# A new attention stage in a fused attention and mixture-of-experts kernel: K and Q once per batch, restacked through DRAM, the shift moved by DMA

## The chip, the cores and the metric

One core of a Trainium2 chip runs the whole kernel in one launch. The metric is device microseconds of that core. One execution of the kernel was also recorded by the profiler; all rows below come from it.

## The reference, cut to what matters

```python
x = x + attn(layernorm(x))              # x: (8, 512, 128), 16 heads of 8
#   Q, K, V = proj(Wq, bq), proj(Wk, bk), proj(Wv, bv)
#   scores = einsum('bhqd,bhkd->bhqk', Q, K) / sqrt(8); attn = softmax(scores)
#   out = einsum('bhqk,bhkd->bhqd', attn, V) @ Wo.T + bo
x = x + ffn(layernorm(x))
#   logits = x @ Wr.T + br; the two best of 8 experts per token, weights by softmax
#   h = relu(x @ W1[e].T + b1[e]); o = h @ W2[e].T + b2[e]; weighted sum over the two
#   layernorm(x + sum) * gamma + beta
```

Everything is float32. All biases are non-zero, gamma is not one.

## The kernel before

The kernel has two parts. `attention` goes over the 8 batches of 512 tokens; `experts` then takes the tokens, sorted by expert, in lots of 256.

**The attention** is a sequence of numbered beats T. A beat works on one key or query tile of 128 rows for a quad of four heads; four beats are a quad (512 keys for four heads), 16 beats a batch, 128 beats in all. Every engine runs the same list of beats in its own program (`beat`, driven by `beats`), and semaphores join them. The middle of the list is a hardware loop over batches, the start and the end are written out.

In a beat T, PE issues (function `beat` of the tensor block) the scores of heads 0 to 3 (`scores`, L873, into `s_psum`, three banks) and, five beats late, the transposed scores (`scores_t`, L888, into `st_psum`, two banks), in the order s0 st0 s1 st1 s2, then `turn` and `side`, then st2 s3 st3, then `values` for the beat seven back (L983: eight instructions, four heads on four column strips of the array). DVE takes the maximum of each head's scores (L669, negated, into `mneg`); after four beats PE turns `mneg` (L904) and DVE adds it to `qs` (L691), so that the transposed scores come out with the maximum subtracted. ACT exponentiates each bank of `st_psum` into `pt` (L530); a transposed score waits until the exponential two before it has emptied its bank, and the values wait for the four exponentials of their beat. The values are copied (`pvs`, L522), turned (L915) and normalised by DVE (L698, L700).

Around this lie side tasks, at most one per beat, given by `side_task`: XT (the transposed normalised x), K and Q for one quad (`split3`, L835 to L837: three passes on fp32r high and low parts), V for half a batch (the same), OT, O, X2T. They all use the one bank `side_psum`; ACT or DVE takes each away (`side_done`). The turns, logits (L925) and counts (L933) use another bank, `turn_psum`. The layout of `qs` and `ks` stacks for each head three groups of 8 rows (high and low parts) and a row for the shift in 32 partitions; here the weights `wh`, `wl` are stacked beforehand, so that the product comes out stacked.

Routing follows in the later beats of each batch: statistics at T offset 34, norm on POOL (35), `xrow` on ACT (36, L576), X2T (37), logits (39), the best two (40, 41), `load` (42), counts (43), places on POOL (44), eight indirect sends of rows to DRAM on POOL (46, L489). The expert weights W1 and W2 are turned by PE in beats -8 to 3 (L1008, `weights_bank`), in the banks of the scores; SP loads them right after the first batch of x and the small weights.

**The experts**: for each lot PE turns the tokens (L1314), computes h in three passes (L1326 to L1328), ACT applies three of four relus (L1210) and DVE the fourth (L1252), PE computes y for two halves (L1337), DVE adds b2 (L1259) and scales (`res`, L1263). POOL copies the goal rows (`goal_now`, L1154), does a fence (L1159) and sends each half with an indirect DMA (L1160); DVE's next `res` of the same half waits until that DMA has landed. A last pass adds both results, the residual and the norm.

Of the kernel before, what the change touches and what calls it, by code (L numbers as in the profile page):

```python
# [26 lines left out]
ds = bass.ds  # L27
# [24 lines left out]
SCORE_ROWS = 3 * HD  # L52
SHIFT_ROW = SCORE_ROWS
ST_LAG = 5
PV_LAG = 7
FIRST_BEAT = -11
LAST_BEAT = GROUPS * (B - 1) + 46
LOOP_FROM = 37
LOOPS = 5
SIDES = 14  # L60
HIGHS = 10
PLACE_STEPS = 1 + TILES + 5
S_BANKS = 3
ST_BANKS = 2
PT_SLOTS = 4


def s_bank(k):

    k %= 4 * GROUPS  # L70
    return 1 if k == 4 * GROUPS - 1 else k % S_BANKS


def s_bank_last_user(k):

    j = k - 1
    while s_bank(j) != s_bank(k):
        j -= 1
    return j


def side_task(T):

    if T % 8 == 0:
        kind, of, n = "V", T // 8, QUADS * B // 2
    elif T % 4 == 2:
        kind, of, n = "K", (T + 6) // 4, QUADS * B
    elif T % 4 == 3:
        kind, of, n = "Q", (T + 5) // 4, QUADS * B
    elif T % GROUPS == 9:  # L90
        kind, of, n = "XT", (T + 7) // GROUPS, B
    elif T % GROUPS == 13:
        kind, of, n = "OT", (T - 29) // GROUPS, B
    elif T % GROUPS == 1:
        kind, of, n = "O", (T - 33) // GROUPS, B
    elif T % GROUPS == 5:
        kind, of, n = "X2T", (T - 37) // GROUPS, B
    else:
        return None
    return (kind, of) if 0 <= of < n else None  # L100
# [3 lines left out]
for _T in range(FIRST_BEAT, LAST_BEAT + 1):  # L104
    if side_task(_T):
        SIDE[side_task(_T)] = len(SIDE)


class Beat:


    def __init__(self, T, turn=0):
        self.T, self.turn = T, turn

    def scores(self):
        return self.T if 0 <= self.T < GROUPS * B else None

    def st(self):
        n = self.T - ST_LAG
        return n if 0 <= n < GROUPS * B else None  # L120

    def pv(self):
        n = self.T - PV_LAG
        return n if 0 <= n < GROUPS * B else None

    def tiles(self, b, j=0, count=TILES):

        at = TILES * b + j
        return slice(at, at + count) if isinstance(self.turn, int) else ds(self.turn * TILES + at, count)

    def every(self, period, offset, count):

        n, r = divmod(self.T - offset, period)
        return n if r == 0 and 0 <= n < count else None

    def wait(self, eng, sem, count, per_batch):

        if isinstance(self.turn, int):
            if count > 0:
                eng.wait_ge(sem, count)  # L140
        else:
            eng.wait_ge(sem, self.turn * per_batch + count)


def expert_weights(t):

    if not isinstance(t.turn, int):
        return ()
    if -E <= t.T < 0:
        return (t.T + E,)  # L150
    if 0 <= t.T < E // 2:
        return (E + 2 * t.T, E + 2 * t.T + 1)
    return ()


def beats(eng, body):

    for T in range(FIRST_BEAT, LOOP_FROM):
        body(Beat(T))
    with eng.Fori(0, LOOPS) as turn:  # L160
        for T in range(LOOP_FROM, LOOP_FROM + GROUPS):
            body(Beat(T, turn))
    for T in range(LOOP_FROM + GROUPS * LOOPS, LAST_BEAT + 1):
        body(Beat(T))
# [31 lines left out]
class Kept:  # L196
# [7 lines left out]
    def count_turns(self, name, eng, table_ready):  # L204
# [3 lines left out]
                            for e in range(E)]  # L208


def attention(nc, x, Wq, bq, Wk, bk, Wv, bv, Wo, bo, Wr, br, W1, b1, W2, beta, kept, sent):
# [1152 lines left out]
```

## Time and profile before

| | us |
|---|---|
| median of three runs | 816.7 (807.27 to 828.5) |
| the profiled execution, whole | 814.83 |
| its span, first to last instruction | 813.1 |
| busy in the span: PE / DVE / ACT / POOL | 675.2 / 569.4 / 463.8 / 266.4 |
| weight loads of PE (overlap its products) | 397.8 |

The attention's beats run from about 34 to 555 us, its last routing to about 605, the experts' lots to 765, and the final pass to the end. An instruction's row gives its line in the kernel, the engine, the tile that it writes and those that it reads, the shape (partitions x elements) and how many are merged (xN). The ends of PE's instructions are modelled; its starts are recorded. Idle time in front of an instruction stands in brackets with what ended it.

### The profile page before, as it was taken

To read this page: it belongs to the slowest core of one execution; us is meant where nothing else is said; L and a number is where in the kernel's file an instruction comes from. 1 tells how busy PE (TensorE), PEld (TensorE's weight loads), DVE (VectorE), ACT (ScalarE), POOL (GpSimd) and SP (SyncE) were. 2 spreads that over 40 slices of the span, in tenths; PEclk is the share of its full clock that TensorE was granted. 3 is DMA by queue.
4 is the path that set the end of the run, shared out by engine and by line. 5 is a ranking of instruction groups with operands and counts; after the bars stand their busy time and mean duration, and the time that the engine had idled before them with its cause. 6 is when DMAs were issued, how large, how long until landed. Compare 5 with 4: busy or idle time off the path is not lost. (4 is left out here: it accounts for less than half of the span.)

```text
span 813.1 us, 15512 instructions
## 1 busy us (share of the span) xinstructions
PE 675.2 (83%) x4154; PEld 397.8 (49%) x4154; DVE 569.4 (70%) x1415; ACT 463.8 (57%) x922; POOL 266.4 (33%) x534
## 2 busy tenths in 40 slices
PE   5899999999999999999999999995109899889300
PEld 4654344445455454444444444333109888788300
DVE  4486679999999999999999998812104455455383
ACT  2345568778778778778778777652103333333142
POOL 4001001002222222222222320414534666666485
PEclk9995589999999999999999999956558999999855
DMA  7300000000000000000000000000032212212352
GB/s 243 85 0 1 0 1 1 1 1 2 5 25 0 7 20 0 10 17 0 7 19 0 10 17 2 18 10 14 17 105 65 62 60 60 65 53 60 107 158 77
DMA packets 36747, 28.54 MB, mean 35 GB/s; under 512 B 3761, under 2 KB 32480, under 8 KB 36714
## 3 DMA queue, kind: packets, MB, share of 16 engines
q1 hardware_dynamic: 30922, 18.48, 8.1%
q0 software_dynamic: 4416, 8.53, 3.0%
q10 hardware_dynamic: 1376, 1.13, 0.5%
q8 instruction: 15, 0.25, 0.1%
q14 instruction: 18, 0.15, 0.1%
HBM read 16.43 MB, written 12.22 MB: 35 GB/s over the span
## 5 line engine op out<-in xcount | busy, mean ns | idle before, releaser
L669 DVE TENSOR_REDUCE mneg<-s_psum 128x1 f32<-128x512 f32 x512 | 326.6, 682 | 55.7 <-PE s_psum L873 52.8
L530 ACT ACTIVATE pt<-st_psum 128x512 f32<-128x512 f32 x512 | 278.6, 598 | 107.6 <-PE st_psum L888 103.8
L888 PE MATMUL st_psum<-qs,ks 32*128 32x512 f32 x512 | 167.6, 454 | 7.5 <-ACT pt L530 5.8
L873 PE MATMUL s_psum<-ks,qs 32*128 32x512 f32 x512 | 161.5, 523 | 3.0 <-DVE w1l L753 1.5
L983 PE MATMUL pv_psum<-pt,vst 128*32 128x512 f32 x1024 | 148.1, 653 | 0.0
L873 PEld LDWEIGHTS s_psum<-ks,qs 32*128 32x128 f32 x512 | 66.9, 192 | 120.3 <-DVE mneg L669 91.4
L888 PEld LDWEIGHTS st_psum<-qs,ks 32*128 32x128 f32 x512 | 77.3, 195 | 61.5 <-ACT pt L530 47.4
L1210 ACT ACTIVATE hid<-h_psum,b1c 128x256 f32<-128x256 f32 x108 | 43.5, 471 | 88.2 <-PE h_psum L1328 88.2
L1337 PE MATMUL y_psum<-w2t,hid 128*128 128x128 f32 x576 | 80.4, 284 | 14.5 <-DVE hid L1252 14.4
L1160 POOL DMA_INDIRECT results<-res,goal_now x72 | 71.5, 994 | 38.8 <-issue 38.8
L1337 PEld LDWEIGHTS y_psum<-w2t,hid 128*128 128x128 f32 x576 | 70.9, 194 | 21.0 <-DVE hid L1252 21.0
L489 POOL DMA_INDIRECT sent<-xrow,placeu x64 | 62.3, 973 | 18.4 <-issue 18.4
L1263 DVE TENSOR_SCALAR res<-ysum,goals 128x128 f32<-128x128 f32 x72 | 25.9, 360 | 57.7 <-DMA results<-res,goal_now 49.9
L540 ACT ACTIVATE hm<-side_psum,bmask,bcol 128x512 fp32r<-128x512 f32 x64 | 49.9, 779 | 26.5 <-PE side_psum L837 24.0
L378 POOL TENSOR_TENSOR vareps<-moments,eps 128x4 f32<-128x4 f32 x8 | 1.6, 201 | 145.3 <-DVE moments L615 145.3
L1326 PE MATMUL h_psum<-xh,w1h 128*128 128x256 f32 x144 | 44.2, 307 | 1.2 <-DVE xl L1235 1.2
L983 PEld LDWEIGHTS pv_psum<-pt,vst 128*32 128x32 f32 x1024 | 20.7, 111 | 43.1 <-issue 42.7
L1328 PE MATMUL h_psum<-xh,w1l 128*128 128x256 f32 x144 | 41.1, 285 | 0.0
L1327 PE MATMUL h_psum<-xl,w1h 128*128 128x256 f32 x144 | 41.0, 284 | 0.0
L460 POOL TENSOR_TENSOR vareps<-moments,eps 128x4 f32<-128x4 f32 x8 | 1.6, 199 | 118.0 <-DVE moments L767 118.0
L835 PE MATMUL side_psum<-xth,wh 128*128 128x512 f32 x64 | 34.5, 539 | 2.1 <-DVE ks L715 1.6
L1314 PE MATMUL x_psum<-ident,lot 128*128 128x128 f32 x74 | 14.8, 283 | 24.5 <-DMA lot<-sent 24.5
(192 smaller groups left out, 1012.7 us busy)
## 6 DMA issues: line engine op xcount, KB each, us to landing
lot<-sent SPq DMA_DIRECT2D x37, 132.0 KB
got<-results SPq DMA_DIRECT2D x16, 256.0 KB, 3.2
xres<-in_L_attn_x_dram SPq DMA_DIRECT2D x8, 256.0 KB, 6.8
pt<-in_L_ffn_W_dram SPq DMA_DIRECT2D x1, 2048.0 KB, 14.4
out_dram<-got SPq DMA_DIRECT2D x8, 256.0 KB, 2.3
results<-res,goal_now POOLq DMA_INDIRECT x72
sent<-xrow,placeu POOLq DMA_INDIRECT x64, 2.3
sent<-tail ACTq DMA_DIRECT2D x4, 132.0 KB, 4.1
```

The costliest lines, as they stand in the source:

```text
L489: nc.gpsimd.indirect_dma_start(out=sent, out_offset=bass.IndirectOffsetOnAxis(ap=placeu[:, j, k:k + 1], axis=0), in_=xrow[:, k, j, :], in_ ...
L530: nc.scalar.activation(pt[:, n % PT_SLOTS, g, :], st_psum[:, k % ST_BANKS, :], ACT.Exp, scale=SCALE).then_inc(exp_done, 1)
L540: nc.scalar.activation(hm[:], side_psum[:, 0, :], ACT.Identity, bias=bmask[:, QUADS * w + c:QUADS * w + c + 1], scale=bcol[:, col:col + 1] ...
L669: nc.vector.tensor_reduce(mneg[:, (n // 4) % 2, n % 4, 32 * g + SHIFT_ROW:32 * g + SHIFT_ROW + 1], s_psum[:, s_bank(k), :], AX_X, ALU.max, ...
L873: mm(s_psum[:, s_bank(k), :], qs[r, q % QUADS, P * (n % 4):P * (n % 4) + P], ks[r, q % QUADS, :], start=True, stop=True).then_inc(s_made, 1)
L888: mm(st_psum[:, k % ST_BANKS, :], ks[r, q % QUADS, P * (n % 4):P * (n % 4) + P], qs[r, q % QUADS, :], start=True, stop=True).then_inc(st_m ...
L983: ins = mm(pv_psum[32 * g:32 * g + 32, 0, :], vst[:, n % 4, 4 * (q % QUADS) + g, :], pt[:, n % PT_SLOTS, g, :], start=(n % 4 == 0), stop=( ...
L1160: nc.gpsimd.indirect_dma_start(out=results, out_offset=bass.IndirectOffsetOnAxis(ap=goal_now[:, h:h + 1], axis=0), in_=res[:, h, :], in_of ...
L1210: nc.scalar.activation(hid[:, f, :], h_psum[:, f, 0:SLOTS], ACT.Relu, bias=b1c[:, FC * e + f:FC * e + f + 1]).then_inc(relu_act, 1)
L1326: mm(dst, w1h[:, k, :], xh[:], start=True, stop=False)
L1328: mm(dst, w1l[:, k, :], xh[:], start=False, stop=True).then_inc(h_made, 1)
L1337: ins = mm(y_psum[:, h, 0:D], hid[:, f, P * h:P * h + P], w2t[:, FC * e + f, :], start=(f == 0), stop=(f == FC - 1))
```

## The change

`attention` is rewritten; small parts of `experts` change.

- The hardware loop and the `Beat` class go; all 158 beats are written out for every engine. The lags grow from 5 to 6 (transposed scores) and from 7 to 8 beats (values).
- K and Q are computed once per batch as one plain fp32 product each (`wt`, `xt`), split by ACT (`high`) and DVE (`low`), stored to DRAM (`parts`) and loaded back by 24 DMAs of SP, head by head, into the stacked layout of `qs` and `ks`, which now have two sets. V and O are plain fp32 products too, one each per batch.
- The scores have four banks. PE's order is s0 s1 st0 st1, early side tasks, s2 s3 st2 st3, values, late side tasks (LOGITS, COUNTS). DVE takes one maximum of two heads (two banks) per instruction.
- The shift: `mneg` is 16 columns per quad, PE turns it in one transpose, ACT copies 16 rows (`shift_rows`), and four DMAs of SP write them into the shift rows of `qs`.
- `turn_psum` is gone: SHIFT, TURN, LOGITS, COUNTS and B1 are side tasks in the one bank `side_psum`, in one order (`SIDE`).
- The V copy moves from DVE to ACT; the high parts of XT and OT go.
- The expert weights are turned in beats 2 to 5, four blocks each, in the banks of `st_psum`; SP issues their loads after the first batch's K and Q have been reloaded.
- Routing offsets: statistics 28, norm 29, `xrow` 30, X2T 31, logits 32, counts 36, places 37, sends 39.
- In the experts ACT applies all four relus, and DVE writes `goal_now` ahead of `res`; POOL keeps the fence and the send.

```diff
-ST_LAG = 5
-PV_LAG = 7
-S_BANKS = 3
+ST_LAG = 6
+PV_LAG = 8
+S_BANKS = 4
...
+def early_tasks(T):
+    if (q := per_quad(T, 4)) is not None:
+        yield "SHIFT", q
+    if (q := per_quad(T, 13)) is not None:
+        yield "TURN", q
+    for kind, offset in (("XT", -14), ("K", -13), ("Q", -10), ("V", -2), ("OT", 26), ("O", 27), ("X2T", 31)):
+        if (b := once(T, offset)) is not None:
+            yield kind, b
...
+def late_tasks(T):
+    for kind, offset in (("LOGITS", 32), ("COUNTS", 36)):
...
+            def load_parts(w, b):
+                z = b % 2
+                sp.wait_ge(parts_stored[w], 32 * (b + 1))
...
+                for r, part in enumerate(((0, 0, 1), (0, 1, 0))[w]):
+                    for g in range(4):
+                        at = 32 * g + HD * r
+                        sp.dma_start(dst[at:at + HD, z].bitcast(F32), by_head[z, w, g, part]).then_inc(kq_in[z], 16)
...
+            def beat(T):                                   # SP
+                if (q := per_quad(T, 4)) is not None:
+                    sp.wait_ge(side_done, SIDE["SHIFT", q] + 1)
...
+                    for j in range(TILES):
+                        sp.dma_start(qs[SHIFT_ROW:P:32, z, c, P * j:P * j + P].bitcast(F32),
+                                     shift_rows[4 * j:4 * j + 4, q % 2, :].bitcast(F32)).then_inc(shift_in, 16)
+                if (b := once(T, -13)) is not None:
+                    store_parts(0, b)
+                if (b := once(T, -10)) is not None:
+                    load_parts(0, b)
+                    store_parts(1, b)
+                if (b := once(T, -8)) is not None:
+                    load_parts(1, b)
+                if T == -8:
+                    sp.dma_start(xres[:, TILES:2 * TILES, :], x_tiles[:, 1]).then_inc(x1_loaded, 16)
+                    sp.dma_start(w1raw, W1.rearrange("e (c p) d -> p (e c) d", p=P)).then_inc(w1_loaded, 16)
...
+                    if g == 2:                             # ACT, after the third exponential
+                        for kind, of in early_tasks(T):
+                            take_side(kind, of)
...
-                nc.vector.tensor_reduce(mneg[:, (n // 4) % 2, n % 4, 32 * g + SHIFT_ROW:32 * g + SHIFT_ROW + 1],
-                                        s_psum[:, s_bank(k), :], AX_X, ALU.max, negate=True).then_inc(max_done, 1)
+                nc.vector.tensor_reduce(mneg[:, (n // 4) % 2, at:at + 2], s_psum[:, k % S_BANKS:k % S_BANKS + 2, :],
+                                        AX_X, ALU.max, negate=True).then_inc(max_done, 2)
...
+                maxima(T, 0)                               # DVE
+                if (b := once(T, 33)) is not None:
+                    dve.wait_ge(side_made, SIDE["LOGITS", b] + 1)
...
+                maxima(T, 1)
+                for kind, of in early_tasks(T):
+                    take_early(kind, of)
...
+            def side(kind, of):                            # PE
+                i = SIDE[kind, of]
+                if i > 0:
+                    pe.wait_ge(side_done, i)
...
+                elif kind in ("K", "Q"):
+                    ins = mm(bank, wt[:, "KQ".index(kind), :], xt[:], start=True, stop=True)
...
+            def beat(T):                                   # PE
+                scores(T, 0)
+                scores(T, 1)
+                scores_t(T, 0)
+                scores_t(T, 1)
+                for kind, of in early_tasks(T):
+                    side(kind, of)
+                scores(T, 2)
+                scores(T, 3)
+                scores_t(T, 2)
+                scores_t(T, 3)
+                values(T)
+                for kind, of in late_tasks(T):
+                    side(kind, of)
...
-                        nc.gpsimd.tensor_tensor(goal_now[:, h:h + 1], goals[:, u & (GOALS - 1), h, 0:1],
-                                                zero2[:, 0:1], ALU.add).then_inc(goals_now, 1)
...
+                        dve.wait_ge(fenced, u * HALVES + h + 1)
+                        nc.vector.tensor_copy(goal_now[:, h:h + 1], goals[:, u & (GOALS - 1), h, 0:1])\
+                            .then_inc(y_done, 1)
```

## Rows read from the trace of the kernel before

**Rows 1.** The page's slices: clock granted to TensorE, tenths, 40 equal slices.

```profile
PEclk9995589999999999999999999956558999999855
```

**Rows 2.** Windows: length, busy us (xinstructions) per engine, clock, DMA share, GB/s; second: L983 alone.

```profile
240.00:320.00 80.00, 78.50 (x494) 38.84 (x494) 74.69 (x173) 65.32 (x127) 21.13 (x43) 1.00 0.02 7
...
197.06:376.91 179.85, 51.14 (x385) 7.55 (x385) 1.00 0.03 9
```

**Rows 3.** Groups by line: busy us, mean ns of one, idle before and its releasers.

```profile
L835 PE MATMUL side_psum<-xth,wh 128*128 128x512 f32 x64 | 34.5, 539 | 2.1 <-DVE ks L715 1.6 <-DVE xtl L722 0.5
...
L590 ACT CAST w1h<-s_psum 128x512 fp32r<-128x512 f32 x8 | 4.7, 586 | 8.1 <-PE s_psum L1008 7.8
```

**Rows 4.** Timeline of PE, one light beat: start us, us, engine, line, tiles.

```profile
512.10 1.06 PE L983 MATMUL pv_psum<-pt,vst 128*32 128x512 f32 x8
513.09 0.58 PE L873 MATMUL s_psum<-ks,qs 32*128 32x512 f32 x3
513.43 0.40 PE L888 MATMUL st_psum<-qs,ks 32*128 32x512 f32 x2
513.76 0.66 PE L904 MATMUL turn_psum<-ident,mneg 128*128 128x128 f32 x4
...
515.00 0.49 PE L888 MATMUL st_psum<-qs,ks 32*128 32x512 f32 x1
515.42 1.06 PE L983 MATMUL pv_psum<-pt,vst 128*32 128x512 f32 x8
```

**Rows 5.** Timeline of ACT and of DVE in the same beat.

```profile
513.86 2.27 ACT L530 ACTIVATE pt<-st_psum 128x512 f32<-128x512 f32 x4 [1.04 <-PE st_psum L888]
...
513.62 1.29 DVE L669 TENSOR_REDUCE mneg<-s_psum 128x1 f32<-128x512 f32 x2 [0.38 <-PE s_psum L873]
```

**Rows 6.** Timeline of PE (logits) and ACT (xrow), near 310 us.

```profile
314.51 1.06 PE L925 MATMUL turn_psum<-wrt,xt 128*128 128x8 f32 x8
...
306.04 1.65 ACT L576 ACTIVATE xrow<-xres,shift,rstd 128x128 f32 x4
```

**Rows 7.** Timeline of SP and PE from the start; a DMA issue row (KB, us to landing).

```profile
1.32 0.49 SPq L354 DMA_DIRECT2D xn<-in_L_attn_Wk_dram  x1
...
5.39 0.86 SPq L360 DMA_DIRECT2D pt<-in_L_ffn_W_dram  x1
...
15.31 1.09 PE L1008 MATMUL s_psum<-ident,pt 128*128 128x128 f32 x4 [2.16 <-DMA pt<-in_L_ffn_W_dram]
...
33.96 0.80 PE L873 MATMUL s_psum<-ks,qs 32*128 32x512 f32 x3 [1.49 <-DVE w1l L753]
...
66.74 1.94 PE L983 MATMUL pv_psum<-pt,vst 128*32 128x512 f32 x8
...
xn<-in_L_attn_Wk_dram SPq DMA_DIRECT2D x1, 64.0 KB, 2.4
```

**Rows 8.** Timeline of PE, two value products at the lower clock.

```profile
85.31 1.94 PE L983 MATMUL pv_psum<-pt,vst 128*32 128x512 f32 x8
...
91.06 1.94 PE L983 MATMUL pv_psum<-pt,vst 128*32 128x512 f32 x8
```

**Rows 9.** Timeline of PE and POOL at the attention's end.

```profile
553.98 1.06 PE L983 MATMUL pv_psum<-pt,vst 128*32 128x512 f32 x8
...
573.09 0.21 POOL L460 TENSOR_TENSOR vareps<-moments,eps 128x4 f32<-128x4 f32 x1
```

**Rows 10.** Timeline of PE, POOL and DVE in the experts' lots.

```profile
652.19 0.36 PE L1326 MATMUL h_psum<-xh,w1h 128*128 128x256 f32 x1
...
656.03 0.37 PE L1326 MATMUL h_psum<-xh,w1h 128*128 128x256 f32 x1
...
655.32 0.99 POOL L1160 DMA_INDIRECT results<-res,goal_now  x1 [0.53 <-issue]
...
657.34 0.99 POOL L1160 DMA_INDIRECT results<-res,goal_now  x1 [0.53 <-issue]
...
657.88 0.50 DVE L1263 TENSOR_SCALAR res<-ysum,goals 128x128 f32<-128x128 f32 x1 [1.27 <-DMA results<-res,goal_now]
```

More of the change, by code:

```diff
@@ L82, in side_task @@
[L82 to L100, printed above, removed]
+KQ_LOADS = 2 * 3 * 4 + 1
@@ L103 @@
+def late_tasks(T):
+    for kind, offset in (("LOGITS", 32), ("COUNTS", 36)):
+        if (b := once(T, offset)) is not None:
+            yield kind, b
 SIDE = {}
 for _T in range(FIRST_BEAT, LAST_BEAT + 1):
[L105 to L142, printed above, removed]
@@ L145, in expert_weights @@
[L145 to L164, printed above, removed]
+    for _task in (*early_tasks(_T), *late_tasks(_T)):
+        SIDE[_task] = len(SIDE)
@@ L367, in _ @@
+            for T in range(FIRST_BEAT, LAST_BEAT + 1):
+                beat(T)
             sp.wait_ge(later_loaded, 16)
@@ L524, in beat @@
+            def beat(T):
+                if (q := per_quad(T, 12)) is not None:
+                    act.wait_ge(pv_made, 4 * q + 4)
+                    if q >= 1:
+                        act.wait_ge(side_made, SIDE["TURN", q - 1] + 1)
+                    nc.scalar.copy(pvs[:], pv_psum[:, 0, :]).then_inc(pv_copied, 1)
+                n = st_of(T)
                 for g in range(4):
@@ L553, in beat_and_gates @@
[L553 to L563 removed]
+                    if g == 1 and (b := once(T, 35)) is not None:
+                        act.wait_ge(gap_done, b + 1)
+                        nc.scalar.activation(gexp[:], gap[:], ACT.Exp).then_inc(gexp_done, 1)
@@ L768, in route @@
                     ins.then_inc(moments2_done, 1)
-                if (b := t.every(GROUPS, 39, B)) is not None:
-                    t.wait(dve, logits_made, b + 1, 1)
-                    nc.vector.tensor_tensor(
-                        logits[:], turn_psum[:, 0, 0:TILES * E].rearrange("p (j e) -> p j e", e=E),
-                        brb[:].unsqueeze(1).to_broadcast([P, TILES, E]), ALU.add).then_inc(logits_read, 1)
-                if t.every(GROUPS, 40, B) is not None:
+                if (b := once(T, 33)) is not None:
+                    dve.wait_ge(side_done, SIDE["LOGITS", b] + 1)
                     for j in range(TILES):
@@ L853, in _, with columns @@
-            nc.tensor.transpose(turn_psum[:, 0, 400:400 + E], wrraw, ident[0:E, 0:E])
-            for n in (2, 3):
-                ins = mm(turn_psum[:, 0, 128 * (n - 1):128 * n], ones[:], rows[:, n, :], start=True, stop=True)
-            ins.then_inc(cols_made, 1)
-            pe.wait_ge(w_ready, 1)
-            pe.wait_ge(cols_ready, 1)
-            def scores(t, g):
-                n = t.scores()
+            pe.wait_ge(w_ready, 1)
+            def columns():
+                pe.wait_ge(b_loaded, 96)
+                pe.wait_ge(consts_ready, 1)
+                pe.wait_ge(bvb_ready, 1)
+                mm(st_psum[:, 0, 384:384 + E], ones[:], brrow[:], start=True, stop=True)
+                nc.tensor.transpose(st_psum[:, 0, 400:400 + E], wrraw, ident[0:E, 0:E])
+                mm(st_psum[:, 0, 256:384], bvb, wt[:, 3, :], start=True, stop=False)
+                mm(st_psum[:, 0, 256:384], ones[:], borow, start=False, stop=True).then_inc(cols_made, 1)
@@ L1009, in beat @@
                     ins.then_inc(turned, 1)
-                if t.T == 2:
-                    pe.wait_ge(b1_loaded, 16)
-                    nc.tensor.transpose(turn_psum[:, 0, 0:E * FC], b1raw, ident[0:E * FC, 0:E * FC])\
-                        .then_inc(b1_turned, 1)
-            beats(pe, beat)
+            for T in range(FIRST_BEAT, LAST_BEAT + 1):
+                beat(T)
             kept.count_turns("tensor", pe, table_ready)
```

764 lines of the change are left out of this document (324 added, 440 removed).

## The prediction

> **What bounds the kernel now.** I read the clock row of the slices first [rows 1]: 5s near 60 to 100 us and again after 525. Then the window of 80 us [rows 2], which gives PE 98%, DVE 93%, ACT 82% and looks like a PE bound. The count of value products in a window is the better measure: eight per beat, 385 in 179.85 us, so 48 beats of 3.74 us, a batch of 16 beats in 59.8.
>
> Then the timeline, because a PE that is called busy is only modelled. The beat from 512.10 to 515.42 has neither K nor Q nor V in it, and takes 3.32 us [rows 4]. Its parts are a chain, not PE work: value products 0.99, scores to transposed scores 0.34, from there to the first exponential 0.43 [rows 5], two exponentials 1.1, the last transposed score 0.03 to 0.05 after them, the next value products 0.42 later: 3.32 in all. The two banks of st_psum make this chain: the third and fourth transposed score need the first two exponentials gone. So a beat has a floor of 3.32, and of the 59.8 us of a batch only 59.8 - 16 x 3.32 = 6.7 us is what a lighter PE or DVE can give back.
>
> **What the change takes away.** Three-pass K and Q per quad (the first of the passes alone 34.5 us [rows 3]) and V per half batch become three side products a batch, O likewise loses its passes; DVE loses the shift addition and most of the subtractions. Two single maxima take 1.29 us [rows 5]. If only the elements count, a pair takes about 1.1; if nothing is saved, 1.29; I take 1.2. Two pairs start 0.53 after their scores and end 2.9 after the beat's first score, inside 3.32. The chain has the same links in the new order (s0 s1 st0 st1, side work, s2 s3 st2 st3, values), and the fourth bank of the scores is no link of it. All 6.7 us could go, if what is added hides.
>
> **What the new batch adds to the floor.** Side work starts 0.67 after the first score [rows 4] and is free until the fourth transposed score may go (0.34 + 0.43 + 1.1 + 0.04 = 1.91, less 0.34 for s2 and s3): 0.91 us. Four transposes take 0.4 (from 0.66, less what overlaps). A plain fp32 product of 512 columns is about 0.45 per instruction (eight on four column strips in 0.99 [rows 4]), two make K or Q, with the change of shape 1.0: +0.1 each. V or O is eight short ones, like the eight of the logits in 1.06 [rows 6]: +0.24 each with the change of shape. Together +0.7; bounds nothing and three times that.
>
> LOGITS and COUNTS come behind the value products, on the chain: 1.06 [rows 6], and half of it for four instructions. Both now share the one side bank with TURN of the next beat, since turn_psum is gone and PE waits there for side_done of the task before. DVE reads them only behind the first pair maximum (0.53 + 1.2 + 0.2 = 1.95 into that beat), so TURN starts at 2.0, the last transposed scores at 2.75 and the values at 3.17 where 2.33 is normal: +0.84, twice a batch. Behind PE's wait stand the beat's last scores, for which DVE and then ACT wait.
>
> ACT has three heavy beats in a row. In the fifteenth of the batch's cycle it takes the V copy (a copy is 0.59 [rows 3]) ahead of the fourth exponential and then xrow, 1.65 us [rows 6]; the next beat's first exponential starts 1.3 us late. That beat carries the xt2 copy and two more of 512 columns (1.5 us in all), and the one after it begins with the pvs copy: its first exponential is 1.26 late, and LOGITS still comes behind its values. So +1.3, then +1.26 + 1.06.
>
> Sum of a batch: 53.1 + 0.7 + 3.6 + 0.5 + 1.7 = 59.6, against 59.8. Over seven batches -2; bounds -35 (all hidden but LOGITS, COUNTS and a little) and +10 (the products three times as dear).
>
> **Shift by DMA.** ACT's copy of 16 rows ends 2.8 us into its beat; four issues, at 0.49 or less [rows 7], bring it to at most 4.8, the landing (2.4 for 64 KB [rows 7], the nearest row) to at most 7.2. The transposed score that waits starts 2 x 3.32 + 0.34 = 7.0 after. With issues of half the price, since they carry four rows and not 128, it lands at 6.2, so I take nothing; late by 1 us in each of 32 quads it costs 32 us. Nothing excludes this but that arithmetic.
>
> **The start.** Today the first scores are at 33.96 and the first value products at 66.74 [rows 7]. After: the transposed x is ready at about 12 us (the first weights land before 5, the norm and its copy follow as today), the bias columns hold PE to 13, K takes 1.8 at half clock, its two parts are ready at 16.6, stored and landed at 20, twelve issues of some 0.4 [rows 7] end at 24.8; Q's store stands behind them in SP's queue and lands at 28, twelve more issues end at 33 and land at 35.5: scores at 35.5. W1 and W2 are issued only behind these; today W1 takes from 5.39 to 15.31 [rows 7], so it lands near 43.5, and PE stands at beat 2 in front of it, with all later scores behind. Sixteen blocks of weights follow, eight at about 1.35 us (transposes 1.09 [rows 7], a copy, a subtraction like a maximum, two banks), eight at 1.1, and the maxima of four beats between: first transposed scores near 68, first values 76.5. That is +10; bounds 0 (transfers in half the time, which ends PE's stand) and +18 (issues at 0.49 and a landing more).
>
> **The tail.** The last values start at 553.98; POOL is then held by the eight sends of batch 6 and starts the last norm at 573.09, 19.1 later [rows 9]. With the routing six to seven beats earlier those sends end about 9.5 us after the last values, and the last batch's own transposes, output product and statistics need 8.5. So -9.5, less 2 for a beat more of lag: -7.5, bounds -11 and 0.
>
> **The experts.** POOL sends every 2.02 us and is full: send 0.99, 0.53 ahead of it [rows 10], fence and goal_now. Without goal_now it needs 1.75, 3.5 a lot. But PE's lot takes 3.84 where two sends take 4.04, and the round trip of one half (655.32 to DVE's next res at 657.88, 2.56, then res, fence, issue [rows 10]) is already about 4.0 and gets DVE's small copy ahead of res. Moving the fourth relu to ACT frees PE from DVE's wait. I take 36 lots x 0.17 = -6; bounds -14 (PE's pace, and the lots that are longer today) and +6 (0.16 for the copy in each).
>
> **Sum.** 814.8 (the profiled execution, 1.9 under the median of the three runs) + 10 - 2 - 7.5 - 6 = 809.
>
> **Rivals.** The side work hides after all: ACT's copies and the shared bank cost nothing, batches take 55, the experts follow PE: +10 - 33 - 7.5 - 12 gives 772, with half of the batches' gain 789. For it speaks that ACT idles 1.04 us in a light beat [rows 5]; against it that the three heavy beats lie together.
>
> A plain engine bound: the beat falls to ACT's own 3.0 us (82% of 3.74 [rows 2]). 128 x 0.74 = 95 less, about 720 with the rest. The 3.32 of a beat without K, Q and V speaks against it.
>
> The clock falls. At the lower level (0.5 in the clock row [rows 1]) a beat took 5.75 [rows 8]. Today it fell when transposed scores ran without value products (near 58) and when the scores ended (near 526); after the change K, Q and V no longer fill PE, and the two slow beats of a batch hold two beats' products in 10 us. If it stays low for two more beats in each of seven batches, 14 x 2 = 28, so 837, slower; it decides from about 1.8 beats a batch on. The Trainium skill ("TensorE: Matmul & The Clock Gate", section "HAM oscillation — how this bites in real kernels") says that a PE whose bursts are broken by waits is put back to half rate again and again. By that rule 837 would be the forecast; the trace agrees for the two falls named and not for the light beats near 512, which ran at full clock.
>
> The shift is late: 1 us a quad, 841, slower.
>
> **Chances.** Little changed (797 to 828) 0.42, where 2% is about what a measurement of this kernel can tell; hidden side work 0.27; plain bound 0.05; clock 0.15; late shift or a start beyond its bound 0.11. So faster 0.32, same 0.42, slower 0.26. The likeliest is 809, on its own 797 to 828. The range 775 to 840 leaves out the plain bound, the end of the hidden case and about half of the two slow ones.
>
> **What would show it.** Right: light beats still at 3.32; in two beats of each batch the transposed scores late behind ACT; TURN behind LOGITS waiting for DVE; first values near 76; the last norm 9 to 10 us behind the last values. Wrong: light beats under 3.2 (the chain is no floor), transposed scores waiting for the shift's DMA, a clock of 0.5 in the middle of the attention, or sends closer than 1.9 us.

## The result, and the profile after

The changed kernel takes 921.0 us (median of ten runs, 899.96 to 937.59) where the kernel before takes 815.6: ratio 1.116, interval 1.108 to 1.124. It is slower by 11.6%, outside the predicted range of 775 to 840. The profiled execution took 923.5 us, its span 921.7. The ratio is that of the fast runs alone (899.96 to 913.20 us for the changed kernel, at a mean granted clock of 0.757 to 0.772), and the profiled run is a slower one (0.750), so the differences below add up to about 15 us more than fast runs show.

Where the 108.6 us between the two spans lie, from the starts of instructions in both traces:

| stretch | before | after | difference | predicted |
|---|---|---|---|---|
| start to first value products | 66.74 | 89.63 | +22.9 | +10 |
| first to last value products (128 beats) | 487.24 | 587.93 | +100.7 | -2 |
| last values to last norm on POOL | 19.11 | 9.18 | -9.9 | -7.5 |
| that norm to the first send of the experts | 42.95 | 42.27 | -0.7 | |
| first to last send of the experts | 147.47 | 142.39 | -5.1 | -6 |
| last send to the end | 49.6 | 50.3 | +0.7 | |

Two rows carry the whole loss, and the others win a little back. The first view is the page: the clock row of the slices, and the groups that answer to [rows 3] and to the score lines (busy us, mean ns of one, idle before and its releasers).

```profile
PEclk9999586575886785695596697558555799999955
...
L634 DVE TENSOR_REDUCE mneg<-s_psum 128x2 f32<-128x1024 f32 x256 | 309.3, 1222 | 216.3 <-PE s_psum L799 212.9
L541 ACT ACTIVATE pt<-st_psum 128x512 f32<-128x512 f32 x512 | 285.8, 596 | 237.5 <-PE st_psum L815 233.1
L815 PE MATMUL st_psum<-qs,ks 32*128 32x512 f32 x512 | 175.1, 538 | 16.3 <-ACT pt L541 15.3
L799 PE MATMUL s_psum<-ks,qs 32*128 32x512 f32 x512 | 153.5, 635 | 30.1 <-DMA qs<-ks 27.1
```

Before, the clock row had one dip near 60 to 100 us and one after 525 [rows 1]. Now 5s and 6s run through the whole attention. The pair maximum takes 1.22 us. DVE and ACT have become engines that wait (213 and 233 us for PE), and PE itself waits for little that is named: 27.1 us for the DMA into `qs`, once, at the start, 15 us for exponentials, 13 for `xrow`, and 13 in the TURNs behind LOGITS and COUNTS.

The second view is a table by stretch of one steady batch, from the first values of tile 0 to those of the next batch; the last line is its value products alone (length, busy us (xinstructions) of PE, its weight loads, DVE, ACT and POOL, then clock, DMA share, GB/s).

```profile
390.99:466.15 75.16, 71.07 (x321) 27.90 (x320) 46.76 (x83) 44.64 (x90) 16.17 (x32) 0.70 0.23 44
384.90:415.70 30.80, 28.84 (x174) 12.51 (x170) 24.61 (x36) 22.84 (x46) 9.58 (x13) 1.00 0.40 73
415.70:460.10 44.40, 42.19 (x152) 15.33 (x150) 22.14 (x46) 21.75 (x44) 6.68 (x18) 0.50 0.11 23
...
390.99:466.15 75.16, 23.66 (x128) 2.87 (x128) 0.70 0.23 44
```

All 128 value instructions of a batch are there, in 75.2 us and not 59.8 [rows 2]. Of this batch 44.4 us run at the lower level of the clock; from the first to the last values of the attention the mean clock is 0.69, where it was 0.93 before. The beats of this batch, worked out from the starts of the values in the timeline (T modulo 16 of the beat that ends with them; h: half clock, m: mixed):

```
T     9    10   11   12   13   14   15   0    1    2    3    4    5    6    7    8
us    3.33 3.33 3.48 3.32 3.33 3.43 4.72 4.98 8.17 5.21 6.17 4.98 7.39 6.17 3.84 3.33
clock 1    1    1    1    1    1    1    h    h    h    h    h    h    h    m    1
```

The light beats of this batch are at 3.32 to 3.33, as [rows 4] had them, and at the full clock. It falls at the end of the beat of 4.72. The timeline of PE there:

```profile
411.21 1.06 PE L873 MATMUL pv_psum<-pt,vst 128*32 128x512 f32 x8
412.20 0.49 PE L799 MATMUL s_psum<-ks,qs 32*128 32x512 f32 x2
412.54 0.90 PE L815 MATMUL st_psum<-qs,ks 32*128 32x512 f32 x2
414.55 0.63 PE L848 MATMUL side_psum<-ident,xrow 128*128 128x128 f32 x4 [1.11 <-ACT xrow L565]
415.10 0.50 PE L799 MATMUL s_psum<-ks,qs 32*128 32x512 f32 x2
415.44 0.55 PE L815 MATMUL st_psum<-qs,ks 32*128 32x512 f32 x2
415.93 1.94 PE L873 MATMUL pv_psum<-pt,vst 128*32 128x512 f32 x8
...
426.89 1.12 PE L829 MATMUL side_psum<-ident,pvs 128*128 128x128 f32 x4 [1.09 <-DVE logits L677]
```

PE stands 1.11 us for `xrow`; the values of the same beat take 1.94, the price of the lower level in [rows 8]. Six of the clock's falls in the attention come right behind this wait; five others come without it. The last line is the TURN that waits for DVE's reading of LOGITS.

The start, which answers to [rows 7], in SP's timeline (start us, us, queue, line, tiles, xissues):

```profile
18.94 0.36 SPq L319 DMA_DIRECT2D parts<-high  x1
19.34 0.43 SPq L320 DMA_DIRECT2D parts<-low  x1
21.68 4.09 SPq L333 DMA_DIRECT2D ks<-parts  x12
25.81 0.34 SPq L319 DMA_DIRECT2D parts<-high  x1
26.20 0.43 SPq L320 DMA_DIRECT2D parts<-low  x1
36.10 4.06 SPq L333 DMA_DIRECT2D qs<-parts  x12
```

and PE's answer to it:

```profile
51.80 0.80 PE L799 MATMUL s_psum<-ks,qs 32*128 32x512 f32 x4 [27.12 <-DMA qs<-ks]
```

The twelve issues of K took 4.09 us, but Q's store behind them landed only just before 36.1, and Q's loads, issued by 40.2, were in at 51.8. The DMA share (the last column but one) in a stretch with K's loads and some of Q's store, and in one with Q's loads alone:

```profile
27.50:34.50 7.00, 0.00 (x0) 0.00 (x0) 0.00 (x0) 0.00 (x0) 0.00 (x0) 1.00 0.57 91
37.00:41.00 4.00, 0.00 (x0) 0.00 (x0) 0.00 (x0) 0.00 (x0) 0.00 (x0) 1.00 0.52 78
```

The share is 0.57 and 0.52 of the 16 DMA engines, with a queue full of work: it looks as if a load of 8 partitions does not spread over all of them.

The end, which answers to [rows 9] and [rows 10]: the last norm, 9.18 us behind the last values at 677.56, and the last sends, on POOL.

```profile
686.74 0.20 POOL L456 TENSOR_TENSOR vareps<-moments,eps 128x4 f32<-128x4 f32 x1 [1.33 <-DVE moments L714]
...
867.63 0.99 POOL L1045 DMA_INDIRECT results<-res,goal_now  x1 [0.53 <-issue]
...
869.55 0.99 POOL L1045 DMA_INDIRECT results<-res,goal_now  x1 [0.53 <-issue]
...
871.40 0.99 POOL L1045 DMA_INDIRECT results<-res,goal_now  x1 [0.53 <-issue]
```

### The profile page after: what moved, and what is told of

It is laid out like the page before. It is cut to its first block and busy times, and to the rows that moved or that the text cites. A ratio compares the mean times of both kernels' runs of the same rounds, so it can differ in the third digit from the quotient of the medians.

```text
span 921.7 us, 13267 instructions
## 1 busy us (share of the span) xinstructions
PE 738.5 (80%) x3718; PEld 370.3 (40%) x3718; DVE 481.8 (52%) x1065; ACT 452.9 (49%) x943; POOL 256.2 (28%) x461
## 5 line engine op out<-in xcount | busy, mean ns | idle before, releaser
L634 DVE TENSOR_REDUCE mneg<-s_psum 128x2 f32<-128x1024 f32 x256 | 309.3, 1222 | 216.3 <-PE s_psum L799 212.9
L873 PE MATMUL pv_psum<-pt,vst 128*32 128x512 f32 x1024 | 195.6, 850 | 0.0
L815 PE MATMUL st_psum<-qs,ks 32*128 32x512 f32 x512 | 175.1, 538 | 16.3 <-ACT pt L541 15.3
L799 PE MATMUL s_psum<-ks,qs 32*128 32x512 f32 x512 | 153.5, 635 | 30.1 <-DMA qs<-ks 27.1
L799 PEld LDWEIGHTS s_psum<-ks,qs 32*128 32x128 f32 x512 | 56.6, 230 | 202.6 <-DVE mneg L634 114.6
L815 PEld LDWEIGHTS st_psum<-qs,ks 32*128 32x128 f32 x512 | 85.3, 246 | 63.6 <-ACT pt L541 57.4
L1095 ACT ACTIVATE hid<-h_psum,b1c 128x256 f32<-128x256 f32 x144 | 56.9, 473 | 67.3 <-PE h_psum L1211 67.3
L1218 PE MATMUL y_psum<-w2t,hid 128*128 128x128 f32 x576 | 70.8, 276 | 0.0
L1144 DVE COPY goal_now<-goals 128x1 uint32 x72 | 11.1, 154 | 62.9 <-DMA results<-res,goal_now 55.4
L829 PE MATMUL side_psum<-ident,pvs 128*128 128x128 f32 x128 | 29.2, 370 | 14.1 <-DVE counts L682 6.7
```

The costliest lines, as they stand in the source:

```text
L634: nc.vector.tensor_reduce(mneg[:, (n // 4) % 2, at:at + 2], s_psum[:, k % S_BANKS:k % S_BANKS + 2, :], AX_X, ALU.max, negate=True).then_in ...
L799: mm(s_psum[:, k % S_BANKS, :], qs[r, b % 2, c, P * (n % 4):P * (n % 4) + P], ks[r, b % 2, c, :], start=True, stop=True).then_inc(s_made, 1)
L815: mm(st_psum[:, k % ST_BANKS, :], ks[r, b % 2, c, P * (n % 4):P * (n % 4) + P], qs[r, b % 2, c, :], start=True, stop=True).then_inc(st_mad ...
L873: ins = mm(pv_psum[32 * g:32 * g + 32, 0, :], vst[:, b % 2, n % 4, 4 * (q % QUADS) + g, :], pt[:, n % PT_SLOTS, g, :], start=(n % 4 == 0), ...
L1095: nc.scalar.activation(hid[:, f, :], h_psum[:, f, 0:SLOTS], ACT.Relu, bias=b1c[:, FC * e + f:FC * e + f + 1]).then_inc(relu_act, 1)
L1218: ins = mm(y_psum[:, h, 0:D], hid[:, f, P * h:P * h + P], w2t[:, FC * e + f, :], start=(f == 0), stop=(f == FC - 1))
```

## The experiments

Theory A: the clock falls where PE stands for about a microsecond with little work around it; the new schedule made such places, and the products that were taken away had covered them. Theory B: a batch has too few products of the full array, wherever they lie. Where no ratio is given, a time is that of one run, beside one of the kernel before; the changed kernel itself spreads from 900 to 938 us, so the next four are told apart by their traces alone.

### One product in front of one wait, and one wait taken away

`e1_fill`, PE, in the side task X2T:

```diff
                 elif kind == "X2T":
+                    mm(bank, wt[:, 0, :], xt[:], start=True, stop=True)
                     pe.wait_ge(xn2_done, of + 1)
```

> One plain fp32 product of 512 columns (about 0.9 us at full clock) is put in front of PE's wait for xrow in the X2T beat; nothing else changes, and its result is overwritten. Theory A (the clock falls because PE stands idle 1.1 us in this one beat): the fall at the X2T beat goes, but PE then meets the LOGITS beat, where TURN waits for DVE, and the clock falls there, one to two beats later; the time stays within 15 us of 923. Theory B (the batch as a whole has too few products of the full array): one product more changes nothing, the clock falls in the X2T beat as before, 923 to 930.

915.3 us, clock 0.77. The fall in the X2T beat is gone, and the clock now falls two beats later, at 338.7 in this batch, in the beat where LOGITS holds TURN (the last line is the stretch that follows):

```profile
335.63 0.99 PE L815 MATMUL st_psum<-qs,ks 32*128 32x512 f32 x2 [0.88 <-ACT pt L541]
...
338.53 0.67 PE L799 MATMUL s_psum<-ks,qs 32*128 32x512 f32 x2
339.00 0.63 PE L815 MATMUL st_psum<-qs,ks 32*128 32x512 f32 x2
340.71 1.12 PE L829 MATMUL side_psum<-ident,pvs 128*128 128x128 f32 x4 [1.08 <-DVE logits L677]
...
338.70:355.80 17.10, 16.02 (x58) 5.23 (x58) 9.02 (x23) 7.65 (x16) 1.26 (x1) 0.50 0.00 1
```

The beat is the one that theory A named, but not the cause: TURN's wait of 1.08 begins at 339.63, when the clock has already fallen, and what stands ahead of the fall is a wait of 0.88 for an exponential. A second fall, at 362.6, does come right behind a wait of TURN, 1.31 us for COUNTS.

`e2_read_first`, DVE:

```diff
-                maxima(T, 0)
...
+                maxima(T, 0)
                 maxima(T, 1)
```

> DVE reads LOGITS and COUNTS ahead of the first pair maximum of the beat, not behind it. Both theories: TURN no longer waits for DVE, the beats of 8.2 and 7.4 us lose about 2 us each at the lower clock. Theory A: the clock still falls in the X2T beat of each batch, since that wait is untouched; 7 x 4 = 28 less, about 895. Theory B: the same, 895.

932.9 us, clock 0.726: both theories missed. TURN waits no more (the beats of 8.17 and 7.39 became 7.01 and 6.20), but a wait that neither had listed came up in five beats, one of them this:

```profile
233.71 0.67 PE L815 MATMUL st_psum<-qs,ks 32*128 32x512 f32 x2 [2.10 <-DMA qs<-shift_rows]
```

The shift is late: the faster beats before it leave less time for K's reload, which is ahead of it in SP's queue. The clock fell there too, at 233.9.

`e3_both` has both edits, `e4_fill_elsewhere` the second edit and the product in the TURN of the last quad, a light beat.

> Both edits of the two kernels before. Theory A: with no beat left in which PE stands for a microsecond, the clock stays at full from the second batch on to the last; batches of 57 to 60 us in place of 71 to 82, 805 to 830 in all. Theory B: the clock still falls in every batch, about 890 to 900.

> The early reading of LOGITS and COUNTS, and the same product once per batch, but in a light beat (the TURN of the last quad), not in the X2T beat. Theory A: the volume is the same as in the kernel with both edits but the stall is there: the clock falls in the X2T beat as with the early reading alone, about 895 to 905. Theory B: the place does not matter, the time is that of the kernel with both edits.

925.3 and 923.4 us. In both the clock falls in every batch, in e3 behind the X2T beat and at the late shift. Theory A's 805 to 830 missed: its list of stalls was short, and in e3 five of the falls come two beats behind the X2T beat, where no wait of a microsecond is left. As the two times are the same, the pair does not tell A from B.

### A stall put into the kernel before

`b1_before_stall`, ACT of the kernel before, ahead of `xrow`:

```diff
+                    nc.scalar.copy(sink[:], kept.w2t[:, 0:16, :])
                     for j in range(TILES):
```

> The kernel before with one more copy of 2048 columns on ACT ahead of xrow, once per batch (about 2.2 us, its result is not used), so that PE waits about 2 us for xrow in the X2T beat. All products of the kernel before are there. Theory A: the clock falls in that beat in most batches, each fall costs 5 to 15 us: 870 to 920 in place of 815. Theory B: the copies cost only themselves, 8 x 2.2 = 18, 825 to 835, the clock stays full.

872.8 us beside 810.9: +62, of which the eight copies are 15. ACT and PE in one batch, and the stretches around it:

```profile
315.95 1.89 ACT L576 COPY sink<-w2t 128x2048 f32<-128x2048 f32 x1
...
317.07 0.50 PE L875 MATMUL s_psum<-ks,qs 32*128 32x512 f32 x1
319.44 1.04 PE L957 MATMUL side_psum<-ident,xrow 128*128 128x128 f32 x4 [1.87 <-ACT xrow L578]
...
261.50:319.60 58.10, 55.23 (x349) 27.23 (x348) 53.30 (x121) 44.91 (x84) 14.83 (x29) 1.00 0.03 9
319.60:326.40 6.80, 6.80 (x27) 3.25 (x26) 3.40 (x10) 4.53 (x9) 1.49 (x3) 0.50 0.00 0
```

The stall alone brings the clock down in every steady batch, with all products of the kernel before in place. Theory B's 825 to 835 falls. It stays down for 6.8 us in this batch, in others from under 4 to 44. One more fall, of 41 us at 411.7, comes behind a wait of 0.61 and not behind the stall; the kernel before has one behind the same wait, at 392.8, for under 4 us.

### The reload and the shift

`f1_stacked`: K and Q come out with permuted rows, so that the parts are stored stacked and loaded by four DMAs of 24 partitions.

```diff
-                for r, part in enumerate(((0, 0, 1), (0, 1, 0))[w]):
-                    for g in range(4):
-                        at = 32 * g + HD * r
-                        sp.dma_start(dst[at:at + HD, z].bitcast(F32), by_head[z, w, g, part]).then_inc(kq_in[z], 16)
+                for g in range(4):
+                    sp.dma_start(dst[32 * g:32 * g + 3 * HD, z].bitcast(F32),
+                                 parts[z, w, 3 * HD * g:3 * HD * g + 3 * HD]).then_inc(kq_in[z], 16)
```

> Only the way through DRAM changes: the columns of the K and Q weights are permuted so that the parts can be stored in stacked order by 12 DMAs of 32 partitions, and loaded by 4 DMAs of 24 partitions with 8 KB rows in place of 12 of 8 partitions with 2 KB rows. Theory C (a reload into 8 partitions is slow, about 14 us for twelve, and holds all that is behind it in SP's queue): first scores near 39 in place of 51.8, the shift no longer comes late after the seventeenth beat of a batch. Theory D (the bytes set the time): first scores stay near 50. Under both the clock still falls at the X2T beat, so 905 to 915 under C, 923 under D.

First scores at 43.55 and not 51.80, though the stores now take twelve issues a part and last until 30.8: the shape of a load bears on its price, nearer to theory C's 39 than to D's 50. But 964.6 us in all, outside both, since those stores stand ahead of the shift:

```profile
252.43 0.79 PE L822 MATMUL st_psum<-qs,ks 32*128 32x512 f32 x2 [4.57 <-DMA qs<-shift_rows]
```

`f2_mended` adds the early reading, X2T behind the values, and `xrow` and `xn` over two beats; `f3_mended_w1` also turns W1 early.

> The stacked store and load, LOGITS and COUNTS read ahead of the first pair maximum, X2T behind the values of its beat with the copy on DVE, xrow and xn split over two beats and the two copies of xrow moved to the beat of offset 37: every place in which PE stood is mended, no product is added. Theory A (stalls of a microsecond bring the clock down): the clock stays full from the second batch to the last, batches of 56 to 59 us, 800 to 815 in all. Theory B (a batch has too few products of the full array): the clock falls in each batch as before, 890 to 910.

> As the mended kernel, and W1 is loaded right behind the small weights and turned while the first reload runs; only W2 is turned between the first beats. Both theories: first value products 8 to 12 us earlier than in the mended kernel, and the time by as much.

954.5 and 931.2 us: the late shift remained (17.9 us of PE's waits in f2), so neither theory was tried by them. First values came 5.4 us earlier in f3, less than forecast.

`g1_pool` and `g2_pool_w1` go back to loads of 8 partitions, but POOL's queue takes them, `xrow` is made by DVE, and the shift has SP's queue nearly to itself.

```diff
+                if (b := once(T, -10)) is not None:
+                    load_parts(pool, 0, b)
...
+                    for j in range(TILES):
+                        ins = nc.vector.tensor_scalar(xrow[:, 0, j, 0:D], xres[:, TILES * b + j, :], rstd2[:, j:j + 1],
+                                                      shift2[:, j:j + 1], ALU.mult, ALU.add)
```

> The store and the loads of 8 partitions are as in the changed kernel, but POOL's queue takes the 25 loads of K and Q (SP's only Q's of the first batch), so that the shift has SP's queue to itself but for the stores. LOGITS and COUNTS are read ahead of the first pair maximum, xrow is made by DVE in place of ACT, xn is split over two beats, the two copies of xrow stand seven beats later. Theory A (stalls of PE bring the clock down; one of them is the shift behind the reload in SP's queue): PE no longer waits for the shift or xrow, the clock stays full from the second batch to the last, batches of 56 to 59 us, 810 to 830 in all with the late start. Theory B (too few products of the full array in a batch): it falls in every batch, 880 to 920.

> The same with W1 loaded behind the small weights and turned while the first reload runs. Both theories: the first value products 5 to 12 us earlier. Theory A: 800 to 820 in all.

942.9 and 889.6 us; both outside what A said, and the first outside B's range too. In g1 PE still waits for `xrow`, now 0.92 us for DVE, and the clock falls there in four batches; why g2, where only W1 comes earlier, mostly lacks this is not shown. In g2 the clock held through whole quads and then fell here, in the timelines of POOL and PE:

```profile
231.50 6.56 POOL L321 DMA_DIRECT2D qs<-parts  x12
...
244.79 0.79 PE L831 MATMUL st_psum<-qs,ks 32*128 32x512 f32 x2 [2.95 <-DMA qs<-shift_rows]
```

Another queue did not help: the shift, four rows a DMA, still comes 3 us late while twelve loads of 8 partitions are under way. The Trainium skill ("DMA: Bandwidth & Descriptors", section "Why a DMA increments its semaphore by 16 and not by 1") says that a DMA uses as many engines as divide its slowest dimension, up to 16, and from SP's and ACT's queues the lowest-numbered ones. By that a load of 8 partitions and a shift of 4 rows, both from SP as in the changed kernel and in e2, meet on the same few engines; the DMA share of 0.52 to 0.57 agrees with 8 of 16. In g2 the loads are POOL's, so the rule for SP and ACT does not explain the lateness there, and its cause stays open. Which engines carried them no row here shows.

### The experts alone

`x1_experts` is the attention of the kernel before with the experts of the changed one.

> The attention of the kernel before with the experts of the changed kernel: all four relus on ACT, goal_now on DVE, POOL left with fence and send. The prediction's term for this part alone is -6 (bounds -14 and +6); the profile of the changed kernel gives -5 between first and last send. So 0.985 to 0.998 of the kernel before, 808 to 814 where that runs 815.

804.1 us beside 815.3, ratio 0.989 (0.969 to 1.009). By the interval it can't be told from no change, nor from the term of -6. In its profile the first values come 6.1 us earlier (60.61), though that attention is the one of before, so the whole time says little here; the sends carry the term: 143.7 us against 147.47, and 142.39 in the changed kernel.

### Products around every wait

`h1_fill_all` has the early reading and this on PE; `h2_fill_all_w1` also turns W1 early.

```diff
+                if kind in ("TURN", "OT", "X2T") or kind == "XT" and of > 0:
+                    mm(bank, wt[:, 0, :], xt[:], start=True, stop=True)
                 if kind == "SHIFT":
                     pe.wait_ge(max_done, 16 * of + 16)
-                    ins = nc.tensor.transpose(side_psum[0:TILES * 4, 0, 0:P], mneg[:, of % 2, :], ident[:])
+                    nc.tensor.transpose(side_psum[0:TILES * 4, 0, 0:P], mneg[:, of % 2, :], ident[:]).then_inc(side_made, 1)
+                    mm(side_psum[64:P, 0, :], wt[:, 0, 64:P], xt[:], start=True, stop=True)
+                    return
```

> LOGITS and COUNTS are read ahead of the first pair maximum, and in every beat with a SHIFT, TURN, XT, OT or X2T PE gets one plain fp32 product of 512 columns more (behind SHIFT, ahead of the others), whose result is overwritten or not read; waits, copies and transfers stay as in the changed kernel. It adds up to 0.9 us of PE work to each of these beats, where a light beat has 0.9 free. If the whole loss of the batches is the clock: the clock stays full from the second batch to the last, batches of 58 to 61 us, 812 to 835 in all (89 for the start, 73 for the first batch, 6 x 59.5, 57 for the last, 246 behind it). If the beats of the new stage are themselves longer than the sum of the prediction has them: batches of 65 us and more at full clock, 850 and more. If a stall of a microsecond brings the clock down whatever PE does around it: 900 and more.

> The same with W1 loaded behind the small weights and turned while the first reload runs: first value products 5 to 12 us earlier, the rest as in the kernel without that, so 803 to 828 if the loss is the clock.

854.3 and 843.6 us. With the early reading, which alone won nothing (e2), more work for PE made the kernel 67 us faster. The windows of one batch and of five in h1:

```profile
223.16:287.58 64.42, 63.21 (x345) 25.13 (x343) 46.77 (x83) 44.56 (x89) 16.40 (x32) 1.00 0.26 52
161.00:492.00 331.00, 322.93 (x1728) 128.57 (x1726) 235.68 (x414) 223.86 (x447) 81.16 (x155) 0.98 0.25 50
```

The clock is full but for three falls of under 4 us each. Copies and transfers are as they were; products fill what was a wait for `xrow`, and the shift is late in five beats, 6.2 us in all. The 812 to 835 missed by 20 because the product is longer than what a light beat has free: such a beat takes 3.96 and not 3.32; the late shift adds to it.

### Waits mended, with and without products

`k2_mended`: early reading, `xrow` by DVE with the statistics of the next batch two beats earlier, `xn` over two beats, the copies of `xrow` at offset 37, W1 early, and the reload in three pieces, each behind the shift of its beat. `k1_mended_fill` is the same with half the products (256 columns, in 11 beats of 16).

```diff
-                    load_parts(0, b)
+                    load_parts(0, b, slice(0, 8 if b else 12))
                     store_parts(1, b)
                 if (b := once(T, -8)) is not None:
-                    load_parts(1, b)
+                    if b:
+                        load_parts(0, b, slice(8, 12))
+                    load_parts(1, b, slice(0, 6 if b else 12))
+                if (b := once(T, -4)) is not None and b > 0:
+                    load_parts(1, b, slice(6, 12))
```

> Waits mended and products added: LOGITS and COUNTS read first, xrow by DVE, xn over two beats, the copies of xrow later, the reload in three pieces that stand behind the shift of their beat (eight loads, ten, six), W1 early, and half the product of before (256 columns, about 0.45 us) in each beat with a SHIFT, TURN, XT, OT or X2T. If the stalls and the clock were all that the batches lost: clock full from the second batch on, batches of 56 to 60 us, 785 to 810 in all, under both kernels. If half the product is too little: falls in every batch, 840 and more.

> The same without the added products. If mending the waits is enough: clock full, batches of 54 to 58 us, 775 to 800. If what is left (ACT and the two banks of the transposed scores pacing PE, LOGITS between the values) still starves PE in some beat: falls in most batches, 850 to 900; the difference to the kernel with products is then what those products give back.

805.7 and 880.0 us. Windows of k1, one batch and the 416 us that ran at the full clock without a break:

```profile
152.84:211.74 58.90, 57.85 (x344) 25.84 (x343) 47.55 (x87) 42.70 (x86) 11.79 (x27) 1.00 0.26 49
118.60:535.00 416.40, 405.96 (x2410) 179.40 (x2407) 330.07 (x568) 300.27 (x596) 100.79 (x193) 1.00 0.23 48
```

and of k2, two batches one after the other:

```profile
232.70:290.10 57.40, 55.62 (x321) 22.99 (x320) 47.41 (x87) 42.96 (x86) 16.42 (x32) 1.00 0.28 57
290.10:361.47 71.37, 70.02 (x321) 27.56 (x321) 47.99 (x87) 43.11 (x86) 17.38 (x33) 0.72 0.22 48
```

k2 shows the size: the same instructions take 57.4 us at the full clock and 71.4 with a fall in the batch. PE no longer waits for the shift in either kernel. Mended waits alone don't keep the clock up. It fell at 318.5, behind the two beats at T of 15 and 0, and in those PE's timeline names no wait at all. So theory A's "about a microsecond" is too strict. What brings the clock down there is not shown; that ACT paces PE in these beats is likely, as its copies and exponentials stand without a gap from 315.4 to 318.8. With the small products in these beats the clock held, for seven batches, so what PE is given to do there bears on it, which theory B had in part.

`k1_timed` is k1 again. `k3_start` also gives ACT's queue W2 and K's first loads, and turns all expert weights before the first scores.

> The kernel with mended waits and half products again, timed. Its one run was 805.7 beside 809.1: ratio 0.985 to 1.0 to the kernel before.

> As the kernel with mended waits and half products, but at the start ACT's queue takes W2 and the twelve loads of K, SP's queue W1 and Q, and all sixteen blocks of expert weights are turned before the first scores. If one queue sets the pace of the reload: first scores near 40 in place of 52, first values near 62 in place of 84, 780 to 790. If the transfer itself does (8 partitions a load, whatever the queue): first scores 48 to 54, only the second half of the weights is won: first values 72 to 80, 790 to 803.

803.3 us, ratio 0.990 (0.983 to 0.996), and 802.1 us, ratio 0.986 (0.976 to 0.997): both intervals stay below 1, so both beat the kernel before, by less than 2%, and the changed kernel by some 118 us. In both profiles the clock held for 365 us. In k3 the first scores came at 44.55, between the two expectations, and the first values at 75.15, as the second had it. With K's loads in ACT's queue and Q's in SP's, issued from 28.19 on, the window shows still half of the DMA engines:

```profile
22.57 4.85 ACTq L316 DMA_DIRECT2D ks<-parts  x12
...
44.55 0.51 PE L813 MATMUL s_psum<-ks,qs 32*128 32x512 f32 x4 [0.93 <-DMA qs<-ks]
...
29.00:32.00 3.00, 2.36 (x11) 1.99 (x12) 1.55 (x3) 1.17 (x2) 0.00 (x0) 0.50 0.53 97
```

From K's first load to the first scores it is 22.0 us, where the changed kernel took 30.1 (21.68 to 51.80): the second queue wins 8 us, and most of the reload stays with the transfer.

## Why the prediction was wrong, point by point

- **The clock, the step that failed.** The rival "the clock falls" was right in kind and given 0.15, with two beats a batch and 28 us in all. It was seven to eight of 16 beats in the batch shown, 44.4 of 75.2 us, and it carries nearly all of the 100.7 us of the batches: with the clock mostly held, the stretch of 587.9 us took 516.6 in h1 and 471.9 in k1. The argument against it was that light beats ran at the full clock near 512. They did so here too (3.32), but not where the clock was already down (4.97 in the first batch), and it looked at the wrong beats: most falls come in the beats that this prediction itself had made heavy, where ACT holds PE (4.65 and 4.50 at the full clock in e1), or behind TURN's wait for COUNTS (e1). The second miss is how long it then stays down, 14 to 68 us a fall and not two beats. The 1.8 beats a batch from which it was to decide are 1.4 by the prediction's own 828, (828 - 809) / 14. How much of this is owed to the products that the change took away was not shown apart from its other differences; that added products, which nobody reads, keep the clock up is shown by k1 against k2, and by h1. The rule of the Trainium skill that the prediction cites ("TensorE: Matmul & The Clock Gate", "HAM oscillation — how this bites in real kernels") pointed the right way and was weighed too low; the waits that it tells of are for DMAs, and longer than the 1.11 us behind which the clock fell here.
- **The batch at the full clock.** The sum was 59.6. Apart from the clock it nearly stands: light beats 3.32 to 3.33 (the chain), the pair maximum 1.22 (1.2 taken), the two ACT beats +1.33 and +1.18 (e1; 1.3 and 1.26 taken), COUNTS +0.57 (k2; 0.5), LOGITS +1.0 (k2; 1.06). The beat behind K's took +0.39 (k2) where 0.1 was taken for K. k2, in which the two ACT beats and the TURN stalls (together 4.2 of the sum) are mended, should then take 55.4 and takes 57.4: small terms were 2 us short.
- **The start.** +22.9 where +10 was summed (bounds 0 and +18). The step that failed is the landing of the reload, put at 2.4 us by the row of a 64 KB load into 128 partitions [rows 7]. Twelve loads into 8 partitions and Q's store behind them took 14.4 us (21.68 to 36.10), so this store landed at 36 and not 28; Q's own loads took 15.7 more, and the first scores came at 51.8 and not 35.5. From there to the first values it was 37.8 us (41 predicted).
- **The shift.** Taken at nothing, with "nothing excludes" being late. In the changed kernel itself no wait for it shows, likely as the beats of the reload are slow; in runs where these are at the full clock it is 0.5 to 4.9 us late, behind or beside the reload, and with the reload in pieces behind it (k1, k2) the wait is gone. The rival (1 us in each quad) had the wait right but not its cause, the reload, which makes it late in one or two quads of a batch. Nor were the issues at half the price: four took 2.15 to 2.22 us at the start, 0.54 to 0.56 each.
- **The tail and the experts.** -9.9 and -0.7 for -7.5, -5.1 for -6. These steps hold; POOL's sends stand 2.01 us apart on the mean, 2.08 before.
- **The rivals on the other side.** "Side work hides" and "a plain engine bound" fell: no batch was under 57 us in any run.

With the clock apart, the change would have cost about 8 us (22.9 - 9.9 - 0.7 - 5.1 + 0.7, with batches near 60; an estimate, with the late shift left out, for which h1 shows 6.2 us of waits): within 2%, the case that the prediction took for the likeliest.

## What to carry over

When a change takes work from a busy TensorE, look at each place where the new schedule lets it wait, and at what is left around that place, before reading the gain off the chain: here a few short waits and starved beats went with a mean clock of 0.69 and not 0.93 over the attention, and products of 256 columns that nobody reads gave back 74 us (880.0 to 805.7). A small urgent DMA can be late beside a bulk transfer whatever queue issues it: keep the bulk in pieces behind the urgent one, and price a load by its partitions, not only its bytes.

## What was not expected of the hardware

- Adding products made a kernel faster: 921 to 854 us (h1), 880 to 806 (k1 against k2), with the granted clock (0.75 to 0.915 and 0.749 to 0.888). Between k1 and k2 the products are the only difference.
- The clock is slow to come back even when PE is nearly always busy: 42.19 of 44.40 us busy in the stretch at half clock of the changed kernel. With the added products of h1 five falls were over in under 4 us.
- Loads into 8 partitions use about half of the DMA engines (share 0.52 to 0.57) from one queue or from two, and 64 KB takes some 1.3 us that way (Q's twelve from 36.10 to 51.80, with W1's load behind them).
